# Second feed-forward product of a macaron block: two token tile pairs at a time or four, with the attention weights cast ahead and the attention step reordered

## What was changed

Four things are done together.

- L2 has no `pr` rounds any more. Each product runs for all four token tile pairs in turn (`j` 0 to 3), so that each weight chunk is loaded once for four uses: 28 chunk loads in a pass where there were 56. The order of the products is P1, P2, P6, P7, P4, P5, P3, over three sets of PSUM banks. S1 to S4, the sums of hidden tiles on VectorE, are formed at full width in four instructions and not in eight. Stores of results wait for `c22` and `c12`, the last of the seven products.
- Wq, Wk, Wv and Wo are cast to bfloat16 into a DRAM scratch (`wbf_scr`) in 16 pieces of 256 rows, one in each group of L1 in pass 1; the loads in L2 of pass 1 then read the scratch.
- In attention, TensorE takes the transposes of q before the transposes of the next x tile and before the q projection; VectorE takes `qt_out` before the layer norm of a later tile; ScalarE puts `at_out(2j)` between the two `q_out`.
- PSUM banks and pages of `xh` are numbered otherwise (L0, L2, projections, context), and the slots go round without a break over the passes.

```diff
-L2_P = ("P1", "P2", "P6", "P5", "P7", "P4", "P3")
-L2_BANK = (0, 0, 1, 2, 1, 1, 2)
+L2_P = ("P1", "P2", "P6", "P7", "P4", "P5", "P3")
+L2_X, L2_Y, L2_Z = (6, 0, 1, 2), (3, 4, 5, 6), (0, 1, 2, 3)
+L2_BANK = (L2_X, L2_X, L2_Y, L2_Y, L2_Y, L2_Z, L2_Z)
...
-NCH = 7 * NG + 7 * 2 * 4
+NCH = 7 * NG + 7 * 4
...
+def slot(hp, r):
+    return (NCH * hp + r) % 8
...
+    wbf_d = ds("wbf_scr", [4, D, D], BF16)
...
             def load_w(buf, i, done):
-                e.dma_start(out=buf[:], in_=w_d[i].rearrange("(c p) n -> p c n", p=128)
+                e.dma_start(out=buf[:], in_=wbf_d[i].rearrange("(c p) n -> p c n", p=128)
                             ).then_inc(done, 16)
...
             def l2(hp):
-                for t in (0, 1, 4, 5, 6, 7, 2, 3):
+                for t in range(8):
                     load_xh(hp, t)
                 if hp == 1:
-                    e.wait_ge(mmp, p1(1, NG - 1, 6))
+                    e.wait_ge(w_cast, 16 * NG)
                     load_w(wk, 1, wk_in)
-                    load_w(wv, 2, wv_in)
                     for t in range(2):
                         load_xa(t)
-                    e.wait_ge(mmp, p2(1, 1, 2, 1))
+                    load_w(wv, 2, wv_in)
+                    e.wait_ge(mmp, p2(1, 2, 3))
                     load_w(wq, 0, wq_in)
-                    e.wait_ge(mmp, p2(1, 1, 3, 1))
+                    e.wait_ge(mmp, p2(1, 5, 3))
                     load_w(wo, 3, wo_in)
                     return
...
+                if hp == 1:
+                    for g in range(NG):
+                        i, rows = g // 4, slice(g % 4 * 256, g % 4 * 256 + 256)
+                        e.wait_ge(mmp, p1(1, g, 0))
+                        e.dma_start(out=wbf_d[i][rows, :], in_=w_d[i][rows, :]
+                                    ).then_inc(w_cast, 16)
                 l2(hp)
...
-                for pr in range(2):
-                    for i, p in enumerate(L2_P):
-                        for ab in range(2):
+                for i, p in enumerate(L2_P):
+                    for j in range(4):
...
+                        for k, g in enumerate(order):
+                            r = N1 + i * 4 + g // 4
+                            if j == 0 and (k == 0 or g % 4 == 0):
+                                e.wait_ge(w_in[slot(hp, r)], 16 * n_w(hp, r))
...
             def q_transposes(t):
                 e.wait_ge(q_nrm, 2 * t + 2)
-                e.wait_ge(xt_ev, min(t + 3, NT))
+                e.wait_ge(xt_ev, min(t + 2, NT))
+                if t >= 3:
+                    e.wait_ge(x2t_ev, min(t - 2, 8))
...
                         project("v", i, 1)
+                    if 0 <= j < NT:
+                        q_transposes(j)
                     if 0 <= j < NT - 1:
                         e1(2 * j + 1)
+                    if i < NT:
+                        project("q", i, 0)
                     if i + 1 < NT:
                         x_transposes(i + 1)
-                    if i < NT:
-                        project("q", i, 0)
-                    if 0 <= j < NT:
-                        q_transposes(j)
                     if i < NT:
                         project("q", i, 1)
...
                 for what in ("S1", "S2", "S3", "S4"):
-                    s_of(hp, 0, what)
+                    s_of(hp, what)
...
+                if hp == 1:
+                    a_stats(0, 0)
+                    a_stats(0, 1)
+                for j in range(4):
+                    e.wait_ge(mmp, p2(hp, 3, j))
+                    e.wait_ge(xh_in[4 + j], 16 * (hp + 1))
```

More of the change, by code:

```diff
@@ L43, with p2 @@
 L1_BANK = (0, 1, 2, 1, 0, 1, 2)
-L2_P = ("P1", "P2", "P6", "P5", "P7", "P4", "P3")
-L2_BANK = (0, 0, 1, 2, 1, 1, 2)
+L2_P = ("P1", "P2", "P6", "P7", "P4", "P5", "P3")
+L2_X, L2_Y, L2_Z = (6, 0, 1, 2), (3, 4, 5, 6), (0, 1, 2, 3)
+L2_BANK = (L2_X, L2_X, L2_Y, L2_Y, L2_Y, L2_Z, L2_Z)
 NG = 16
-N1, N2 = 7 * NG, 7 * 2 * 2
+N1, N2 = 7 * NG, 7 * 4
 NP = N1 + N2
-NCH = 7 * NG + 7 * 2 * 4
+NCH = 7 * NG + 7 * 4
 def p1(hp, g, i):
     return NP * hp + 7 * g + i + 1
-def p2(hp, pr, i, ab):
-    return NP * hp + N1 + 14 * pr + 2 * i + ab + 1
+def p2(hp, i, j):
+    return NP * hp + N1 + 4 * i + j + 1
+def slot(hp, r):
+    return (NCH * hp + r) % 8
 def l2_done(hp):
@@ L66, in chunk @@
     return ap[gc * 128:(gc + 1) * 128, :]
-L0_BANK = (6, 0, 3, 1, 4, 2, 5)
-XS = (0, 1, 6, 7, 2, 3, 4, 5)
+L0_BANK = (4, 5, 6, 0, 1, 2, 3)
+XS = (4, 5, 6, 7, 0, 1, 2, 3)
 SPILL = 6
@@ L138, in build_program @@
     E1, U2, U3, CC = 0, 1, 2, 3
+    E1_OF = (0, 1, 3, 4)
     qb = at_("qb", QB, [128, 2, D], F16)
@@ L206, in build_program @@
     ps_t = ps("ps_t", [128, 8, 128], F16)[:]
-    PR = [bank[0], bank[3], bank[1], bank[2]]
-    CT = [bank[4], bank[5]]
+    PR = [bank[4], bank[5], bank[0], bank[1]]
+    CT = [bank[2], bank[3]]
     AT = bank[6]
@@ L257, in build_program @@
     L1D = {"u2": 1, "u3": 2, "c22": 3, "c21": 4, "c12": 5}
-    L2D = {n: k + 1 for k, n in enumerate((
-        "c11a", "c11b", "u2a", "g12a", "u2b", "g12b", "u3a", "g22a", "c22a", "g21a",
-        "u3b", "g22b", "c22b", "g21b", "c21a", "c21b", "c12a", "c12b"))}
+    L2D = {n: k + 1 for k, n in enumerate(
+        [f"c11{j}" for j in range(4)] + [w + str(j) for j in range(4) for w in ("u2", "g12")]
+        + [w + str(j) for j in range(4) for w in ("u3", "g22", "g21")]
+        + [w + str(j) for w in ("c21", "c22", "c12") for j in range(4)])}
     def n_l1a(hp, g, what):
@@ L266, in n_l1d, with n_l2d, n_l2a, n_s @@
         return 80 * hp + 5 * g + L1D[what]
[L268 to L275, removed]
+    def n_l2d(hp, what):
+        return 36 * hp + L2D[what]
+    def n_l2a(hp, j):
+        return 4 * hp + j + 1
+    def n_s(hp, what):
+        return 4 * hp + {"S1": 1, "S2": 2, "S3": 3, "S4": 4}[what]
     def last_l0(hp, b):
@@ L281, in n_w @@
     def n_w(hp, r):
-        return (r - N1) // 8 + 1 if hp == 0 else 7 + 21 * (hp - 1) + r // 8 + 1
+        return sum(1 for h in range(hp + 1) for c in range(0 if h else N1, NCH)
+                   if slot(h, c) == slot(hp, r) and (h, c) <= (hp, r))
     def wait_chunk_slot(e, hp, r):
@@ L403, in load_chunk @@
                     e.wait_ge(pr_mm, len(units))
+                w = slot(hp, r)
                 if r < N1:
-                    e.dma_start(out=wl1[:, r % 8, :, :], in_=k1c_d[r]).then_inc(w_in[r % 8], 16)
+                    e.dma_start(out=wl1[:, w, :, :], in_=k1c_d[r]).then_inc(w_in[w], 16)
                 else:
[L407 to L410, removed]
+                    i, q = (r - N1) // 4, (r - N1) % 4
+                    e.dma_start(out=wl2[:, w, :, :], in_=k2c_d[i][:, q * 2048:(q + 1) * 2048]
+                                ).then_inc(w_in[w], 16)
             e.dma_start(out=idn[:], in_=id_d).then_inc(id_in, 16)
@@ L512, in load_xa @@
                 else:
-                    e.wait_ge(mmp, p2(1, 1, 1, 1))
-                    e.wait_ge(sdn, n_s(1, 1, "S4"))
+                    e.wait_ge(mmp, p2(1, 1, 3))
+                    e.wait_ge(sdn, n_s(1, "S4"))
                 e.wait_ge(out_st[t], 16)
@@ L653, in l0 @@
                                 e.wait_ge(at_ev, 2 * NT)
-                            elif hp == 2 and b in (4, 5):
+                            elif hp == 2 and b in (2, 3):
                                 e.wait_ge(cx_ev, 3 * 31)
                             elif hp == 2:
[L657 to L661, removed]
+                                wait_read_out(e, len(units) - 4 + (4, 5, 0, 1).index(b))
+                            elif hp:
+                                e.wait_ge(l2d, n_l2d(hp - 1, f"c12{L2_Z.index(b)}" if b in L2_Z
+                                                     else f"c21{L2_Y.index(b)}"))
                             for c in range(8):
@@ new lines, in l2 @@
+                for i, p in enumerate(L2_P):
+                    for j in range(4):
+                        if hp == 1 and p == "P3" and j == 1:
+                            x_transposes(0)
+                        b = L2_BANK[i][j]
+                        if j == 0 and p in s_of:
+                            e.wait_ge(sdn, n_s(hp, s_of[p]))
+                        if j == 0 and p in ("P1", "P2"):
+                            e.wait_ge(l1a, n_l1a(hp, NG - 1, "r11" if p == "P1" else "r21"))
+                        if p == "P1" and j == 0:
+                            e.wait_ge(ev0, last_l0(hp, b))
+                        elif p == "P1" and j == 1:
+                            e.wait_ge(l1a, n_l1a(hp, NG - 2, "r11"))
+                        elif p == "P1":
+                            e.wait_ge(l1d, n_l1d(hp, NG - 2, "c21" if j == 2 else "c12"))
+                        elif p == "P2":
+                            e.wait_ge(l2a, n_l2a(hp, j))
+                        elif p == "P6" and j == 0:
+                            e.wait_ge(l1a, n_l1a(hp, NG - 1, "r11"))
+                        elif p == "P6" and j < 3:
```

(115 more changed lines are left out.)

93 lines of the change are left out of this document (20 added, 73 removed).

## What the kernel has to compute

```python
def _L0_ffn_ref(x, k0, k1, k2, s0, s1, s2):      # _conn_dense(k, x) = x @ where(k, 1, -1)
    h = jnp.concatenate([x, -x], axis=-1)        # 2048
    h = s0 * _conn_dense(k0, h)                  # -> 4096
    h = jax.nn.relu(h) * 2
    h = s1 * _conn_dense(k1, h)                  # 4096 -> 4096
    h = jax.nn.relu(h) * 2
    return s2 * _conn_dense(k2, h)               # 4096 -> 1024

def _L0_attn_ref(x, Wq, Wk, Wv, Wo, bo):         # 16 heads of 64
    q, k, v = x @ Wq.T, x @ Wk.T, x @ Wv.T
    attn = causal_linear_attn(q, k, v)           # softmax(q), elu(k)+1, buckets of 64 tokens
    return attn @ Wo.T + bo

x = x + 0.5 * _L0_ffn_ref(_layernorm(x), ...)
x = x + _L0_attn_ref(_layernorm(x), ...)
x = x + 0.5 * _L0_ffn_ref(_layernorm(x), ...)
```

## Baseline

| | us |
|---|---|
| median of 3 runs | 2824.23 (2822.84 to 2835.57) |
| the profiled execution, its own time | 2823.52 |
| span of its slowest core in the profile (core 7) | 2821.8 |
| spans of the eight cores | 2807.2 to 2821.8 |
| TensorE matmul busy (PE) | 2699.8 (96%) |
| VectorE busy (DVE) | 976.5 (35%) |
| ScalarE busy (ACT) | 717.4 (25%) |
| GpSimd busy (POOL) | 167.0 (6%) |
| DMA traffic | 313.88 MB, 111 GB/s on average |

### Profiler output for the unedited kernel

The page is one execution under the profiler, slowest core; times in us unless marked ns, Lnnn a source line. Parts: engine busy times, 40 slices in busy tenths (PEclk is TensorE's granted clock), DMA queues, the critical chain, the costliest instruction groups (busy, mean ns, idle before and its releaser), DMA issues.

```text
span 2821.8 us, 36737 instructions; the slowest of 8 cores (2807.2 to 2821.8 us)
## 1 busy us (share of the span) xinstructions
PE 2699.8 (96%) x13328; PEld 1227.0 (43%) x13328; DVE 976.5 (35%) x1267; ACT 717.4 (25%) x1163; POOL 167.0 (6%) x287
## 2 busy tenths in 40 slices
PE   5999999989999999887999999999999999999998
PEld 2444444434444444333444444444444444444443
DVE  6666666432211111324776442111114221111142
ACT  3444444202311111003566342111110241111110
POOL 0022222200000000001000000000000000000000
PEclk9999999999999999998999999999999999999999
DMA  5455554654022222774110222222236402222255
GB/s 180 134 174 171 178 157 154 184 191 143 22 75 79 75 77 77 176 185 110 62 38 31 101 87 68 76 78 75 79 120 209 142 23 75 75 79 75 76 164 176
DMA packets 133310, 313.88 MB, mean 111 GB/s; under 512 B 15632, under 2 KB 15632, under 8 KB 132624
## 3 DMA queue, kind: packets, MB, share of 16 engines
q1 hardware_dynamic: 98496, 190.39, 23.2%
q0 software_dynamic: 34208, 119.56, 12.7%
q10 hardware_dynamic: 432, 1.57, 0.2%
HBM read 250.65 MB, written 69.21 MB: 113 GB/s over the span
## 4 chain that ended last, share of the span: by engine, by line
PE 89%; DMA 6%; issue 1%; ACT 1%; DVE 1%; SPq 1%; POOL 0%; DVEq 0%; ACTq 0%; POOLq 0%
PE ps L706 54%; PE ps L663 15%; PE ps L753 11%; PE ps L810 8%; DMA wl<-k2c_scr 4%; DMA u<-k 1%; ACT xt L1012 1%; PE ps L804 0%; SPq L408 0%; PE ps_t L779 0%; PE ps L825 0%; DMA pg<-x_scr 0%; PE ps_t L624 0%; DMA xst<-x_scr 0%; DMA stg<-k 0%
## 5 line engine op out<-in xcount | busy, mean ns | idle before, releaser
L706 PE MATMUL ps<-act,wl 128*128 128x512 f16 x7168 | 1548.5, 379 | 5.5 <-DVE tmp L1279 2.6
L706 PEld LDWEIGHTS ps<-act,wl 128*128 128x128 fp8e4 x7168 | 700.9, 98 | 851.8 <-issue 7.8
L663 PE MATMUL ps<-xnf,d0w 128*128 128x512 f16 x2048 | 450.4, 382 | 8.0 <-DVE d0w L1170 6.4
L663 PEld LDWEIGHTS ps<-xnf,d0w 128*128 128x128 fp8e4 x2048 | 200.9, 98 | 250.3 <-issue 15.3
L935 ACT ACTIVATE act<-ps,deriv 128x512 f16<-128x512 f32 x256 | 174.6, 689 | 344.3 <-PE ps L663 344.2
L753 PE MATMUL ps<-wl,hid 128*128 128x512 fp8e4 x1024 | 227.4, 381 | 13.6 <-DMA wl<-k2c_scr 13.5
L753 PE MATMUL ps<-wl,act 128*128 128x512 fp8e4 x768 | 183.1, 398 | 23.9 <-DMA wl<-k2c_scr 23.9
L971 ACT ACTIVATE hid<-tmp,deriv 128x512 f16<-128x512 f32 x64 | 46.1, 720 | 560.4 <-DVE tmp L1290 560.4
L1279 DVE TENSOR_TENSOR tmp<-ps,tmp 128x512 f32<-128x512 f32 x64 | 44.3, 692 | 374.2 <-PE ps L706 369.8
L753 PEld LDWEIGHTS ps<-wl,hid 128*128 128x128 f16 x1024 | 99.2, 98 | 139.4 <-issue 23.7
L1285 DVE TENSOR_TENSOR tmp<-ps,tmp 128x512 f32<-128x512 f32 x64 | 44.2, 691 | 320.3 <-PE ps L706 320.3
(11 more groups left out here) (132 smaller groups left out, 1604.0 us busy)
## 6 DMA issues: line engine op xcount, KB each, us to landing
wl<-k1c_scr SPq DMA_DIRECT2D x336, 256.0 KB, 2.5
wl<-k2c_scr SPq DMA_DIRECT2D x224, 256.0 KB, 5.5
k1c_scr<-wl POOLq DMA_DIRECT2D x112, 256.0 KB, 2.8
stg<-k SPq DMA_DIRECT2D x64, 256.0 KB, 5.8
d0w<-d_scr SPq DMA_DIRECT2D x24, 512.0 KB, 3.3
xh<-x_in POOLq DMA_DIRECT2D x18, 512.0 KB, 13.6
u<-k SPq DMA_DIRECT2D x16, 512.0 KB, 6.7
x_scr<-xh POOLq DMA_DIRECT2D x16, 512.0 KB, 5.4
```

What stands on the lines that cost most here:

```text
L663: i = e.matmul(bank[b], d0w[:, nb % 3, c, q * 128:(q + 1) * 128], xnf[:, c, th * 512:(th + 1) * 512], start=(c == 0), stop=(c == 7))
L706: m = e.matmul(bank[b], wl1[:, r % 8, c, :], act[:, L1_B[p], c, :], start=(i < 3 and c == 0), stop=(c == 15), skip_group_check=True)
```

## Timing with the edit

New time over old: 0.9749, so faster.

| | before | after |
|---|---|---|
| median of the comparison, us | 2823.53 | 2754.18 |
| the profiled execution, its own time | 2823.52 | 2754.31 |
| span of its slowest core | 2821.8 (core 7) | 2752.8 (core 1) |
| spans of the eight cores | 2807.2 to 2821.8 | 2740.1 to 2752.8 |
| TensorE matmul busy | 2699.8 (96%) | 2680.0 (97%) |

The ratio is 0.9749, with a 95% interval of 0.9716 to 0.9783: 2.5% faster. One of the four executions of the change took 3129.31 us, with the four cores of one die at a granted clock of 0.86; it, and executions like it of the other kernels, count in the medians but not in the ratios, and no profile shown is of one.

A forecast was written before the change was run, and what follows sets the result against it. TensorE was taken to bound the kernel nearly everywhere, leaving its idle time to win. From 2824 us, 50 us in L2 and 13 us in attention were subtracted, giving 2761 us, range 2740 to 2790.

The forecast's parts named there:

- the attention term: In attention, q transposes waited 17.3 us, 14 times, for the x tile's copy; the new order was to save 13 us.
- the L2 term: In L2, passes 0 to 2 ran 56.5 us over the clean length; halved chunk traffic and doubled time should save 50.
- the whole excess over the clean 96.8 us: In L2, passes 0, 1 and 2: 15.3 + 34.2 + 7.0 = 56.5 us, named chunk waits being 37.4 of it.
- The 6 us kept back for late x pages in pass 1: In L2 of pass 1, 6 us left out of the saving, since late x pages may hold VectorE.
- One step: In L2, 1 MB of chunks should arrive within 13.8 us at the 185 to 215 GB/s moved before.
- The prediction's way to be slower: In L1 of pass 1, 16 casts beside chunk loads and late x pages hold TensorE, giving about 2845 us; slower: 0.03.
- What was said to stay: The single 8.9 us wait at the start of attention stays; stores at the end, after the last product, gain nothing.

## Review

### Why the prediction was right, term by term

The prediction was 2761 us (2740 to 2790): 2824, less 50 us of waits and slow matmuls in L2 that the reuse of weight chunks would remove, less 13 us of waits in attention that the new order would remove. Measured were 2754.18 us. Both mechanisms were right; the attention term was too small by 6 us and the L2 term by 3 us.

**The main cause.** Each weight chunk of L2 is used for four token tile pairs, so that a product gives 64 matmuls (13.8 us) for the next 1 MB of chunks where it gave 32 (6.9 us), with half the loads. With that alone undone (56 loads in a pass again, all else of the change kept) L2 was 50.4 us longer over the four passes, and the profiled execution took 2800.86 us against 2754.31. With the loads halved but held back to 6.9 us ahead of their use, L2 was 37.7 us longer. The short time between the release of a slot and its next use was thus the larger part, and the doubled volume, on top of the short time, the smaller one (50.4 - 37.7 = 12.7 us). What the volume alone would cost is not shown: the run meant for it, with 28 copies beside the 28 loads, lengthened the landing of the chunks instead (11.2 us against 5.9 in pass 2).

**L2: 50 us were predicted, 53.4 us came** (15.5, 30.8 and 7.1 us in passes 0, 1 and 2). The reading that the whole excess over the clean 96.8 us (L2 of pass 3, where nothing waited) goes with the chunk waits, and not only the 37.4 us that are named as waits, was right: waits gave 34.7 us, and matmuls that no longer run at a low granted clock 18.5 us. The 6 us kept back for late x pages in pass 1 were too many and had another cause: 3.5 us stayed, mostly two chunk waits of 1.5 and 1.2 us, and none on VectorE.

One step was weaker than its outcome. The prediction expected the chunks in time because 1 MB would pass at the 185 to 215 GB/s that L2 moved. At that rate 1 MB takes 4.9 to 5.7 us, which is less than the old 6.9 us too, so the average rate could not tell the two kernels apart. What tells them apart is the spread of the landing times. Of the 49 chunk loads issued within an L2 stage before, those that took longer than 6.9 us to land were 14, 29, 7 and 4 in passes 0 to 3 (none over 7.9 us in pass 3), which follows the order of the time over the clean length. Of the 21 after, those that took longer than 13.8 us were 0, 4, 0 and 0, and pass 1 is the one stage with a wait left. The loads themselves became little faster outside pass 1: the median went from 5.3 to 5.2 us in pass 0 and from 5.9 to 5.2 us in pass 2.

**The casts.** Casting the attention weights ahead was counted inside the 34.2 us by which L2 of pass 1 exceeded the clean length. Undone alone, the casts cost 6.5 us of L2 there, 7.9 us in all; added alone to the kernel before, they take 13.4 us off that stage (6.0 and 9.7 us on the mean of the eight cores). The prediction's way to be slower, casts that hold up L1's chunk loads, did not happen: L1 of pass 1 takes 386.9 us with and without them, with the DMA engines 38% busy instead of 27%.

**Attention: 13 us were predicted, 19.1 us came** up to L0 of pass 2. The term was too small. It held back 4 us of the 17.3 us of waits in case they returned as a wait for the normalization of q; that wait stayed at its one time of 4.3 us (4.2 before). In all, TensorE's idle time in that stretch fell by 16.1 us (34.4 to 18.3) and its matmul time by 3.0 us (284.4 to 281.4); the prediction had not counted the latter, and its cause is not shown. With the old order put back the stretch took 320.1 us against 299.7, and the kernel 2773.1 us. About 3 us were given back behind it, in L0 and L1 of pass 2 (505.5 us against 502.9).

**What was said to stay, stayed**: the wait at the start of attention (8.9 us before, 11.0 after) and the stores at the end (11.3 us from the last matmul to the end of the span before, 12.1 after).

**What the prediction did not see**: the rest of L2's new order (when pages are loaded, which product comes when) seems to cost time where chunks are tight. With the reuse alone undone, passes 0 and 2 took 118.8 and 110.2 us, against 112.2 and 103.8 in the kernel before (3.5 and 3.1 us more on the mean of the eight cores, from one execution of each). That the later pages and the 2 MB input load are what the chunks meet there is argued from the run in which the halved loads were held back to 6.9 us ahead of their use, where four chunks took 16.6 us to land beside that 2 MB load; it was not isolated.

### What to carry to other kernels

Where TensorE waits for streamed weights, compare the time from a slot's release to its next use with the time that a load takes to land beside everything else in that stage, and take the slowest load and not the median; in L2 here the same 256 KB took from 3.9 us at the median (pass 3 after) to 20.6 us at the longest (pass 1 before). Using a chunk for more tiles while it is there lengthens the time to the next use and halves the loads; it did not shorten the usual landing by much in pass 0, which the casts cannot touch (a median of 5.3 us before and 5.2 after). What counted was how many loads took longer than the time to the next use: 14 of 49 before and none of 21 after in pass 0. And price a wait at more than its length: in L2 here 34.7 us of waits came with 18.5 us of slow matmuls.

### What the hardware showed that was not expected

- After a wait of 9.9 us TensorE ran 3.2 us at a granted clock of 0.50, the 1.2 GHz level, and the next 14 us at 0.89 on average; in the L2 stages of the changed kernel without a wait it was 1.00. The Trainium skill, "TensorE: Matmul & The Clock Gate", "Part 1: The HAM clock gate", states that the array's clock is halved when TensorE is idle and released by activity; the trace agrees, with 0.50 behind the wait and 1.00 in the 27.6 us ahead of it.
- A load that casts fp32 to bfloat16 is counted by the 2 MB that it writes, but it holds the DMA engines for longer: with the weights loaded so in L2 the software queue took 66.6% of 16 engines over 106.6 us for 12.98 MB, against 41.0% over 100.3 us for 13.63 MB, 1.8 times as much engine time per MB.
- A copy from DRAM to DRAM in the queue of the chunk loads delays them by more than a further load would: 256 KB chunks landed in 11.2 us behind such copies in L2 of pass 2, against 5.9 us in the same stage of the kernel before, with 56 loads and no copies.
- TensorE can lose time without a wait: in the run with those copies, L2 of pass 3 took 115.1 us on the slowest core where it takes 96.7 in the change, busy throughout, at a granted clock of 0.81 for the last 103.6 us. The cause is not shown.
